# VectorE makes a tile's scatter places ahead of its route weights, and POOL's four pairs of scatters stand ahead of the roots of the queries

## What was changed

On POOL the bias of the values (`bias_values`) goes behind the first pair of scatters. A new wait, `scores_masked`, for VectorE's masking of the cross scores of tile d stands ahead of the second pair; the third goes behind the exponentials and the fourth behind the first biased queries, ahead of `power_h2`, which was ahead of the fourth pair. On VectorE the gate of the shared expert becomes two calls of its own (`shared_plus`, `shared_gate`) around `x_norm`, `place` goes behind `x1_norm` and `route_weigh` behind `cross_out_low`. The wait for the earlier store of `meta` moves from `route_weigh` to `place`, which is now its first writer.

```diff
@@ -568,20 +568,24 @@
                 at(a, power_x)
                 at(c, power_h1)
                 at(a, scale_x)
-                at(d, bias_values)
                 for k in range(0, 2):
                     at_slot(f, scatter, k)
-                at(d, exponentials_made)
+                at(d, bias_values)
+                at(d, scores_masked)
                 for k in range(2, 4):
                     at_slot(f, scatter, k)
-                at(c, first_queries_biased)
+                at(d, exponentials_made)
                 for k in range(4, 6):
                     at_slot(f, scatter, k)
-                at(e, power_h2)
+                at(c, first_queries_biased)
                 for k in range(6, TOP_K):
                     at_slot(f, scatter, k)
+                at(e, power_h2)
                 at(c, power_queries, 0)
                 at(c, power_queries, 1)
+
+            def scores_masked(t):
+                wait_alone(pool, sig["cross_masked"], 2 * t + 2, sig["pool_held"])
 
             def exponentials_made(t):
                 wait_alone(pool, sig["cross_exp"], t + 1, sig["pool_held"])
@@ -1119,22 +1123,26 @@
                 nc.vector.tensor_tensor(chosen[:, :], rest[:, :], logits[:, 0:EXPERTS], ALU.not_equal)\
                     .then_inc(sig["top_mask"], 1)
 
+            def shared_plus(t):
+                dve.wait_ge(sig["shared_exp"], t + 1)
+                nc.vector.tensor_scalar_add(sh_p[:, :], sh_e[:, :], 1.0).then_inc(sig["shared_plus"], 1)
+
+            def shared_gate(tile):
+                t, slot, uses = tile
+                dve.wait_ge(sig["shared_plus"], t + 1)
+                nc.vector.reciprocal(xrow[slot][:, GATE:GATE + 1], sh_p[:, :]).then_inc(sig["shared_gate"], 1)
+
             def route_weigh(tile):
                 t, slot, uses = tile
                 n1 = t + 1
                 dve.wait_ge(sig["top_mask"], n1)
                 dve.wait_ge(sig["route_exp"], n1)
                 nc.vector.tensor_tensor(rkept[:, :], rexp[:, :], chosen[:, :], ALU.mult).then_inc(sig["route_kept"], 1)
-                dve.wait_ge(sig["shared_exp"], n1)
-                nc.vector.tensor_scalar_add(sh_p[:, :], sh_e[:, :], 1.0).then_inc(sig["shared_plus"], 1)
                 dve.wait_ge(sig["route_kept"], n1)
                 nc.vector.tensor_reduce(rsum[:, :], rkept[:, :], AX.X, ALU.add).then_inc(sig["route_sum"], 1)
-                dve.wait_ge(sig["shared_plus"], n1)
-                nc.vector.reciprocal(xrow[slot][:, GATE:GATE + 1], sh_p[:, :]).then_inc(sig["shared_gate"], 1)
                 dve.wait_ge(sig["route_sum"], n1)
                 nc.vector.reciprocal(rrec[:, :], rsum[:, :]).then_inc(sig["route_recip"], 1)
                 dve.wait_ge(sig["route_recip"], n1)
-                dve.wait_ge(sig["meta_stored"], 16 * t)
                 nc.vector.tensor_scalar_mul(meta[:, EXPERTS:], rkept[:, :], rrec[:, :]).then_inc(sig["route_w"], 1)
 
             half_way = []
@@ -1191,6 +1199,7 @@
                     dve.wait_ge(sig["beyond_moved"], n2)
                     nc.vector.tensor_tensor(ranks[:, :], ranks[:, :], extra[:, :], ALU.add).then_inc(sig["moved"], 1)
                     dve.wait_ge(sig["moved"], n2)
+                dve.wait_ge(sig["meta_stored"], 16 * t)
                 nc.vector.tensor_tensor(meta[:, 0:EXPERTS], ranks[:, :], chosen[:, :], ALU.mult)\
                     .then_inc(sig["slots_kept"], 1)
                 wait_alone(dve, sig["slots_kept"], n1, sig["dve_held"])
@@ -1309,12 +1318,14 @@
                 at(a, x_moments)
                 at(f, route_choose)
                 at(c, x1_add)
+                at(f, shared_plus)
                 at(a, x_norm)
+                at_slot(f, shared_gate)
                 at(c, x1_norm)
+                at_slot(f, place)
+                at(e, cross_out_low, 1)
                 at_slot(f, route_weigh)
-                at(e, cross_out_low, 1)
                 at(b, self_mask)
-                at_slot(f, place)
                 at(d, cross_mask, 0)
                 at(d, cross_mask, 1)
                 at(d, cross_max)
```

## The computation

```python
x = layernorm(x + self_attention(x))            # one head, causal
# cross attention: 16 heads of 128, 4 groups of keys and values
q, k = rmsnorm(x @ Wq + bq), rmsnorm(ctx @ Wk + bk)
v = ctx @ Wv + bv
x = layernorm(x + softmax(q @ k.T * scale + mask) @ v @ Wo)
# experts
logits = x @ gate_w.T                            # 64 experts
topv, topi = top_k(logits, 8)
W = zeros.at[topi].set(softmax(topv))
inter = silu(gate) * up                          # of every chosen expert, 64 wide
out = sum over experts of (inter * W) @ down
out += sigmoid(x @ sh_gate1_w.T) * shared_expert(x)
x = layernorm(x + out)
```

## Baseline

| | |
|---|---|
| time before | 1657.19 us (1657.05 to 1657.48) |
| profiled execution | 1645.5 us, span 1643.8 us |
| PE busy | 1458.1 us (89%) |
| DVE busy | 1165.0 us (71%) |
| POOL busy | 996.6 us (61%) |
| ACT busy | 803.5 us (49%) |
| POOL scatters, slot_scratch<-xrow, 256 of them | 270.0 us busy, 1055 ns each, idle before them 262.0 us |
| PE transposes of queries, bank_c<-identity,q_work | 73.3 us busy, idle before them 52.0 us |

### Its profile

One profiled execution on the slowest core, in us unless ns is written; L12 is line 12 of the kernel. 1 busy time (PEld: TensorE's weight loads), 2 busy tenths in 40 slices (PEclk: granted clock), 3 DMA queues, 4 the chain that ended last, 5 costly groups with the idle time before them and its releaser, 6 DMA issues. The chain is left out here.

```text
span 1643.8 us, 35870 instructions
## 1 busy us (share of the span) xinstructions
PE 1458.1 (89%) x9744; PEld 1208.8 (74%) x9744; DVE 1165.0 (71%) x3731; ACT 803.5 (49%) x2678; POOL 996.6 (61%) x991
## 2 busy tenths in 40 slices
PE   3799999999999989999999998749999999999685
PEld 2688888888888878878888887637777677777453
DVE  3568778778678777777777776455787787655486
ACT  3565565554565655455455455124444444444353
POOL 3346666766666666666566656427777777777321
PEclk8899999999999999999999998769999999999798
DMA  7332322322322311211221123958877787785796
GB/s 270 121 109 91 117 68 90 115 68 90 115 68 90 115 48 52 77 64 51 66 75 48 63 69 86 311 158 250 246 232 232 230 249 233 237 248 164 302 421 255
DMA packets 182741, 246.42 MB, mean 150 GB/s; under 512 B 30732, under 2 KB 159321, under 8 KB 178148
## 3 DMA queue, kind: packets, MB, share of 16 engines
q1 hardware_dynamic: 148948, 169.71, 32.8%
q0 software_dynamic: 27648, 69.28, 11.4%
q10 hardware_dynamic: 6032, 6.13, 1.1%
HBM read 136.19 MB, written 117.19 MB: 154 GB/s over the span
## 5 line engine op out<-in xcount | busy, mean ns | idle before, releaser
L558 POOL DMA_INDIRECT slot_scratch<-xrow x256 | 270.0, 1055 | 262.0 <-DVE xrow L1197 112.4
L1584 POOL DMA_INDIRECT expert_out_scratch<-y,target x320 | 318.5, 995 | 125.4 <-issue 71.0
L836 ACT ACTIVATE q_work<-q_work 128x128 f32<-128x128 f32 x512 | 151.1, 298 | 130.0 <-DVE q_work L1040 129.9
L1643 PE MATMUL bank_g<-gu,x_turned 128*128 (+1 forms) x1408 | 194.9, 282 | 8.4 <-issue 5.8
L1702 ACT ACTIVATE x_turned<-bank_x 128x512 f32<-128x512 f32 x176 | 105.1, 597 | 191.6 <-PE bank_x L1625 183.4
L761 PE MATMUL bank_d<-wo_w,o2t 128*128 128x256 f32 x1536 | 194.5, 287 | 2.0 <-DVE o2t L959 2.0
L761 PEld LDWEIGHTS bank_d<-wo_w,o2t 128*128 128x128 f32 x1536 | 188.7, 194 | 2.7 <-DVE o2t L959 2.7
L1643 PEld LDWEIGHTS bank_g<-gu,x_turned 128*128 128x128 f32 x1408 | 172.5, 193 | 21.3 <-issue 19.2
L507 POOL TENSOR_TENSOR q_rs<-q_ve,minus_half 128x8 f32<-128x8 f32 x64 | 106.7, 1667 | 73.3 <-DVE q_ve L1030 72.9
L609 PE MATMUL bank_c<-wq_w,x1t 128*128 128x512 f32 x576 | 146.1, 399 | 4.0 <-DVE x1t L959 3.4
L1810 DVE COPY y<-bank_y 128x512 f32<-128x512 f32 x160 | 110.6, 691 | 54.4 <-DMA expert_out_scratch<-y,target 42.2
(11 more groups left out here) (245 smaller groups left out, 3359.6 us busy)
## 6 DMA issues: line engine op xcount, KB each, us to landing
x_rows<-slot_scratch SPq DMA_DIRECT2D x320, 136.0 KB
results<-expert_out_scratch SPq DMA_DIRECT2D x32, 1024.0 KB, 8.8
slot_scratch<-zeros SPq DMA_DIRECT2D x16, 816.0 KB, 4.5
dp<-in_down SPq DMA_DIRECT2D x161, 64.0 KB, 9.6
slot_scratch<-zeros SPq DMA_DIRECT2D x8, 1088.0 KB, 9.4
gu<-in_gate_up SPq DMA_DIRECT2D x11, 768.0 KB, 10.3
expert_out_scratch<-y,target POOLq DMA_INDIRECT x320
token_row_scratch<-xrow SPq DMA_DIRECT2D x32, 136.0 KB, 1.8
```

Of the source, the lines that this page charges most:

```text
L558: nc.gpsimd.indirect_dma_start(out=slot_d[:, :], out_offset=bass.IndirectOffsetOnAxis(ap=xrow[slot][:, SLOT8 + k:SLOT8 + k + 1].bitcast(U3 ...
L836: last = nc.scalar.activation(q2s[:, h, :], q2[:, h, :], ACT.Square, accum_out=q2_ss[:, h:h + 1])
L1584: nc.gpsimd.indirect_dma_start(out=y_d[:, :], out_offset=bass.IndirectOffsetOnAxis(ap=target[n % 8][:, j:j + 1], axis=0), in_=y[s % 4][:, ...
L1643: mm = nc.tensor.matmul(bank_g[:, s % 2, j * P:(j + 1) * P], xt[s % 2][:, j, c, :], w, start=(c == 0), stop=(c == C - 1))
```

## Timing with the edit

Change in run time: -4.0%.

The changed kernel took 1588.87 us (median of 10 runs, 1582.61 to 1595.76), the kernel before in the same comparison 1655.84 us (10 runs, 1644.83 to 1664.19). The ratio is 0.960, 95% interval 0.957 to 0.9629: 67 us faster, where the forecast was 38 us (from a sum of 39) and its range began at 1605 us. The profiled execution after took 1589.24 us, with a span of 1587.5 us.

What follows compares the result with a forecast made beforehand. The prediction took TensorE to set the attention phase's pace: at most 1.47 us gained at the first query transposes, 0.2 us off for contention, 1.25 us x 31 tiles = 39 us, giving 1619 us, range 1605 to 1641 us.

Steps and rivals of the forecast that it cites:

- a sum of 39: Attention loop: 1.25 us gained a tile x 31 tiles = 39 us, with the expert phase unchanged.
- the wait at the first transposes bounds the phase: Attention phase: TensorE sets the pace; its wait at the first query transposes is 23.2 us in 13 passes.
- the roots come 2.5 us earlier: POOL, attention phase: the queries' roots directly follow the root of h2, at 700.6, 2.5 us earlier.
- The size of the wait: First query transposes: TensorE is free only at 704.83, so it gains at most 1.47 us.
- The 0.2 us taken off for contention: First query transposes: 0.2 us off the gain, as the root lies beside VectorE's 256-wide normalisation, which would stretch.
- The later steps of the loop: Attention loop: VectorE's work before the masks keeps its length.
- The way to be slower: Attention phase: place operations delay the output projection's subtraction, contention eats the gain: about 1 us x 32 tiles, 1689 us; slower 0.06.

## Review

### Why the forecast had the right sign and mechanism, and too small a size

**The cause.** TensorE sets the pace of the attention phase, and it lost 1.6 us a tile on average waiting at the first transposes of the queries, because POOL made the roots of their variances only behind two scatters for another tile (2.5 us). With the roots directly behind the root of h2 that wait is gone, and a step is 28.7 to 28.9 us instead of 30.7 to 31.8. This was tested: with only that root moved ahead of the last pair, everything else as before, the kernel took 1619.2 us against 1656.9; with POOL's whole new order and VectorE's old one 1601.4; with both, 1588.9.

**That the wait at the first transposes bounds the phase, and that the roots come 2.5 us earlier: right.** The normalisation of the queries waited 2.32 us for the roots and waits 0.47 us now; the transposes follow the product before them without a gap, and TensorE's idle time from the first roots to the last fell from 62.9 to 16.9 us.

**Where the sum fell short.** It was one product, 1.25 us of wait a tile for 31 tiles, 39 us. The loop became 63 us shorter (68 against the second profile of before): 46 us (44) of TensorE's idle time and 17 us (23) of its busy time. So the wait was sized 5 to 7 us too small, and the busy time, put at nothing, is the larger part of the miss.

**The size of the wait: the term that failed first.** The sum took 1.47 us from one tile, took 0.2 off and multiplied by 31. That tile was a short one: the tiles alternate, 0.93 and 2.03 us in the first half, 1.71 and 2.29 us in the second, and behind a tile in which the clock fell, as this one was, the short wait is shorter still (0.70 and 1.47 us). The forecast itself had quoted 23.2 us in 13 passes, 1.8 us a tile, and did not use it. The page of the kernel before has the total over all tiles, 48.5 us:

```profile
L706 PE MATMUL bank_c<-identity,q_work 128*128 128x128 f32 x512 | 73.3, 290 | 52.0 <-DVE q_work L1049 48.5
```

Either would have given 48 us or more instead of 39, with nothing taken off.

**The 0.2 us taken off for contention: wrong.** The 256-wide normalisation of h2 runs beside the root of the queries now and takes 0.41 us, as it did before. The same operation does stretch where it makes x of a younger tile beside POOL's scaling of 256 columns, before as now (the kernel before, 0.73 us in each of 30 tiles, and 0.41 us in the two that have no neighbour):

```profile
713.89 0.72 POOL L520 TENSOR_TENSOR x_g<-x_hat,gamma_b 128x256 f32<-128x256 f32 x1
714.04 0.73 DVE L970 TENSOR_SCALAR x<-h,h_mv,h_rs 128x256 f32<-128x256 f32 x1 [0.53 <-POOL h_rs L507]
```

The Trainium skill, "SBUF — State Buffer", section "SBUF: two separate sides", says that the port pair that VectorE and GpSimd share is an exclusive lock, held for a whole instruction, between a GpSimd operation and a VectorE one that is in a mode with two ports or has two inputs from SBUF. The stretched operations agree: 0.73 us here, 1.28 us for a 64-wide one beside the bias of the values before, 1.19 us in the run with VectorE's order alone. The 0.41 us beside a root of 1.65 us, in 30 tiles of the changed kernel, does not agree with it; the measurement decides, and a root of 8 columns was not seen to hold up a neighbour.

**The clock: put at nothing.** In four tiles of the first profile of before and six of the second, TensorE's granted clock fell behind a wait of 2.02 to 2.3 us. Over the next 4.6 us it averages 0.63 of full speed, a mix of the full level of 2.4 GHz and the half level of 1.2 GHz. The way from the first transposes to the second took 7.0 us instead of 5.6, so four tiles make about 5.5 us of busy time and six about 8. The next wait is 0.25 us shorter for it, so that such a tile costs the loop 1.1 us. With the waits gone there was no such tile, neither in the changed kernel nor with POOL's order alone nor with the one root moved. The Trainium skill, "TensorE: Matmul & The Clock Gate", section "Part 1: The HAM clock gate (the "warmup" mystery)", says that the clock has two states and falls back when the engine has been idle; the trace agrees, though only some of the long waits were followed by it (4 of 13 and 6 of 12), and a tile's removed wait was worth more than its length where this followed. The step of the last tile but one belongs here too. Before, TensorE waited 2.1 us ahead of it and then stood at the half level from 992.3 to 999.1 us; now it has neither. Its busy time in that step (before, then the changed kernel) fell by 2.9 us, and it is 25.6 and 25.8 us, without the half level, with POOL's order alone and with the one root moved:

```profile
990.31:1021.01 30.70, 28.53 (x174) 24.57 (x175) 21.93 (x54) 14.34 (x55) 17.76 (x16) 0.89 0.18 60
934.80:962.10 27.30, 25.59 (x177) 22.12 (x175) 21.62 (x52) 14.54 (x55) 17.25 (x16) 1.00 0.17 59
```

**The later steps of the loop: wrong to call them unchanged.** The forecast had VectorE's work ahead of the masks keep its length. In every other tile of the second half before, the last operation of the route weights took 1.28 us beside the bias of the values, VectorE came 1.1 us late to the first queries' bias, and TensorE's query projections took 6.1 us instead of 5.6; on average of the second half 5.8 and now 5.6. In the first half the operation was stretched as often, and the projections kept their 5.6 us. TensorE's way between the two transposes, in tiles without a fallen clock, shrank from 5.64 to 5.37 us in the first half, the second transposes having started right behind POOL's scaling. Read step by step, TensorE's busy time in a step without a fallen clock went from 29.0 to 28.7 us in the first half and on average from 29.3 to 28.9 us in the second, about 10 us over the loop. Together: 46 us less idle time, 5.5 and 2.9 us of clock, 10 us of such pieces. That is 64 to 65 us, against 63 us in the profiles (969.6 to 906.8). Against them stand 2 us in the step of tile 0, which this profile of before went through faster than any other, and 1 us in the step half way, where the changed kernel's clock fell and this profile's did not. The 1 to 2 us that are left are not assigned.

**What VectorE's half of the change is worth.** Alone it made the kernel slower, 1668.3 us: the slots come early, but POOL's roots still stand behind the third and fourth pairs, and the place operations collide with POOL's bias of the values. On top of POOL's half it gave another 12 us (1601.4 to 1588.9); of that the profiles show 7 us in the loop (913.8 to 906.8), and the rest lies outside of it, where nothing was changed and two profiles of one kernel differ by more. It makes POOL's chain from the slots to the roots start earlier; with POOL's order alone that chain was full, 14.0 us with no gap of over 0.31 us, and in the second half, where placing takes three operations more, it set a step of 29.2 us.

**The way to be slower.** It was put at 1689 us: the place operations would hold up the subtraction for the output projection. In the changed kernel the subtraction starts 10.4 us behind the first transposes, as before, and the projection directly behind the transposes ahead of it: the place operations take about 0.22 us each but for one (0.55 us), since the bias has moved away. In the run with VectorE's order alone a milder form of it did appear: that kernel is 11 us slower, and the projection starts 0.4 us later behind the first transposes.

**Where the end is now.** From 500 to 900 us TensorE is busy 395.35 of 400 us, and the rest is the one stop half way. On this reading a further change to the order has little left to take there.

### What to carry to other kernels

Where one wait repeats in every step of a loop, size it from its total over the whole loop, not from the step on the screen: neighbouring steps here waited 0.93 and 2.03 us. Ask too what the engine's busy time loses with the wait: here that was 17 to 23 us beside 46. A small operation that the bounding engine needs (a root of 8 columns) goes ahead of long ones that nobody waits for soon, and the work that it overtakes has to find room elsewhere: moving the root alone gave 38 us, giving the scatters earlier slots as well 67. And the two halves of a reordering can have opposite signs when tried alone, as when one moves operations under a neighbour that they collide with and the other moves that neighbour away.

### What the hardware showed that was not expected

- A wait of 2.02 to 2.3 us on a TensorE that is otherwise full was followed, in 4 of 13, 6 of 12 and 8 of 12 cases in three profiles, by a granted clock of 0.63 on average for 4.6 us; waits of up to 1.73 us at the same place never were. The twelve products of the self-attention projection took 3.40 us in one such tile instead of 2.35.
- A 64-wide VectorE operation on two operands from SBUF took 1.19 us beside POOL's addition of 1.27 us, and 0.22 us otherwise, while a 256-wide normalisation beside a POOL root of 8 columns was not stretched (0.41 us) and the same operation beside POOL's scaling of 256 columns was (0.73 us).
- Two profiles of the same unchanged kernel have spans of 1643.8 and 1662.3 us; of that, 4.8 us are in the attention loop (2.3 in the step of tile 0, 2.2 in two more tiles of low clock), 4.0 us ahead of it and 9.7 us behind it. Differences between kernels are better read in the stretch that the change touches.
